# An attention and mixture-of-experts kernel: a fifth tile's own pad, five first-row sums ahead of the last tile, second rows fetched by single token tiles

## The chip, the cores and the metric

The kernel runs on one core of one Trainium2 chip. The metric is the device time in microseconds (us), as the median of several runs. Engines are called PE (TensorE matmul; PEld is its weight load), DVE (VectorE), ACT (ScalarE), POOL (GpSimd) and SP (SyncE). SPq, POOLq and so on are the sequencers that feed them. L313 is line 313 of the kernel before.

## The reference, cut to what matters

```python
x = x + xattn(layernorm(x), ctx)          # x: (4, 512, 512), operands rounded to an fp8 grid
ln = layernorm(x)
topk_w, topk_idx = top_k(softmax(ln @ Wr), 2)
topk_w = topk_w / sum(topk_w)
for i in range(8):                        # eight experts, F = 512
    w_i = sum(topk_w * (topk_idx == i))
    output += w_i * ((silu(ln @ Wg[i]) * (ln @ Wu[i])) @ Wd[i])
x = x + output
```

There are 2048 tokens (16 token tiles of 128 rows). Each goes to two of eight experts, so there are 4096 expert rows.

## The kernel before, in words

**First part (to about 140 us).** The attention is computed batch by batch. Each token's row, with its layernorm factors, is scattered by indirect DMAs of POOL into a DRAM array `grouped`, in which each expert has a region of its own. The last tile of an expert is partly empty, and a "pad" (a DMA of 128 zero rows, 260 KB, from the tile `zero`) is written behind the last row of each expert.

**Second part (140 to 485 us).** The tiles of `grouped` are worked on in order, expert by expert. With the reference's inputs there are 36 tiles, numbered 0 to 35 here: experts 0 to 7 have 5, 4, 4, 5, 4, 5, 5 and 4. Tiles 0 and 1 (`EARLY = 2`) are started while the last tokens are still routed. For each tile SP loads 128 rows (`load_rows`), ACT normalises them (`normalise_rows`, which sets `rows_ready`), PE turns them (`turn_rows`), multiplies by the gate and up weights (`gate_up`, 24 matmuls), then by the down weights (`down`, 12 matmuls). ACT copies the product to `yt` (`result`), and SP stores it to the DRAM array `results` (`store_result`, and in the loop `rows_and_result`). On PE the order of one step is `turn_rows(t)`, `down(t-2)`, `turn_hid(t-1)`, `gate_up(t)`. On ACT it is: wait until DVE has made `hid` of tile t-1, `normalise_rows(t)`, `silu(t-1)`, `high_rows(t)`, `result(t-2)`, `high_hid(t-1)`, and `result` first waits until the result before it has been stored. Each engine runs its own program in order; the number of tiles is read from a table `tab` at run time, so the loops have a part for the tiles beyond 32 (`tiles_of`) and a fixed part.

**Where the pads stand.** SP's program at the start of the second part is: the pad of tile 2's expert, `load_rows(2)`, the pad of tile 3's expert, `load_rows(3)`, then the pads of experts 0 to 4 (`PADS_BY_SP = 5`), `store_result(0)`, a wait for all pads, and the loop, whose first step is `load_rows(4)`. POOL issues the pads of experts 5 to 7 once rows 3 are loaded, between the load of expert 1's gate weights and that of its up weights. So tile 4, the fifth, is the first that waits for all pads. The pad is one call:

```python
sp.dma_start(grouped[ds(pad, P), :], zero[:, :]).then_inc(done, 16)
```

**Weights.** POOL loads each expert's three matrices (1 MB each: `Wg`, `Wu`, `Wd`) and splits each into a high and a low part in `wsplit`. Two raw buffers alternate.

**Third part (from about 430 us).** Each token's two result rows are fetched from `results` by indirect DMAs of POOL, one per token tile (256 KB): first the rows of the lower-numbered expert ("low", "first rows") for all 16 token tiles, then those of the higher-numbered ("high", "second rows"). Before each pair of token tiles POOL waits until as many result tiles have been stored as the table entry `T_ROWS` of the pair's second token tile says. DVE adds `wmix * row` to the token tile, once for low, once for high, for 12 of the 16 token tiles (0, 2, 4, 6 and 8 to 15); SP stores each sum to the output. PE and ACT do the other four (`MIXED_BY_PE`).

DVE's program per tile is `gate(t)` (`hid`, which PE's `turn_hid` needs), `low_rows(t+1)`, `low_hid(t)`. Its mixing begins after the last tile, as low 0, then low n+1 and high n in turn.

Of the kernel before, what the change touches and what calls it, by code (L numbers as in the profile page):

```python
# [34 lines left out]
EARLY = 2  # L35
NTILE = (TOPK * B * S + E * (P - 1)) // P + EARLY
NENTRY = NTILE + 1
NFULL = TOPK * B * S // P
# [1 line left out]
NCLEAR = NFULL - 6  # L40

FIRST_TILES = TB * 2
PADS_BY_SP = 5

PAIR = 2

MIXED_BY_PE = (1, 3, 5, 7)

T_PAR, T_WREADY, T_ROW, T_PAD, T_FREE, T_LAST, T_TILES, T_ROWS, T_END = (
    0, 48, 96, 144, 152, 160, 162, 163, 195)

BITS = 4
# [32 lines left out]
def xattn_moe(nc, x, ctx_in, Wr, Wg, Wu, Wd, out):  # L87
    with ExitStack() as ctx:
# [3 lines left out]
        def sem(name):  # L92
            return ctx.enter_context(nc.semaphore(name))
# [25 lines left out]
        zero = sb("zero", [P, DW], F32)  # L119
# [50 lines left out]
        tab = sb("tab", [P, T_END], I32)  # L170
# [28 lines left out]
        ps_upto, ps_ident = ps[7][:, 0:2 * NT], ps[3][:, 0:P]  # L199
# [19 lines left out]
        grouped = nc.dram_tensor("grouped", [ZROW + P, DW], F32, kind="Internal").ap()  # L219
# [27 lines left out]
        w_split, w_first_two, w_ready = sem("w_split"), sem("w_first_two"), sem("w_ready")  # L247
        w_high = sem("w_high")
        early_cleared, early_shift = sem("early_cleared"), sem("early_shift")
        counts_done, first_padded, second_padded = sem("counts_done"), sem("first_padded"), sem("second_padded")  # L250
        padded_pool = sem("padded_pool")
        rows_known, dve_h = sem("rows_known"), sem("dve_h")
        diag_ready, rows_mixed, row_moved = sem("diag_ready"), sem("rows_mixed"), sem("row_moved")
        ident_turned = sem("ident_turned")
# [1 line left out]
        padded, rows_loaded, rows_ready = sem("padded"), sem("rows_loaded"), sem("rows_ready")  # L256
# [3 lines left out]
        tiles_done, yt_ready, yt_stored = sem("tiles_done"), sem("yt_ready"), sem("yt_stored")  # L260
# [26 lines left out]
        def table_value(eng, column, low, high=NTILE):  # L287
            return eng.value_load(tab[0:1, column:column + 1], min_val=low, max_val=high)

        def tile_numbers(eng):  # L290

            tiles_ = table_value(eng, T_TILES, NFULL)

            def begin(b, least):
                bits_below = (1 << b) - 1
                return nc.s_assert_within((tiles_ & bits_below) + least, least, least + min(bits_below, NTILE - NFULL),
                                          skip_runtime_bounds_check_because="no more than NTILE - NFULL tiles lie beyond NFULL")

            first = [begin(b, EARLY + 1) for b in range(BITS + 1)]
            return tiles_, first, [begin(b, EARLY) for b in range(BITS + 1)]  # L300
# [10 lines left out]
        def pad_expert(eng, e, done=padded):  # L311
            pad = eng.value_load(tab[0:1, T_PAD + e:T_PAD + e + 1], min_val=0, max_val=ZROW - P)
            eng.dma_start(grouped[ds(pad, P), :], zero[:, :]).then_inc(done, 16)  # L313

        block = ctx.enter_context(nc.Block())

# [1 line left out]
        def _(sp):  # L318
# [51 lines left out]
            pad_tile(EARLY, first_padded)  # L370
            for parity in scattered[2]:
                sp.wait_ge(parity, 16 * (NT - EARLY_TILES))
            sp.wait_ge(first_padded, 16)
# [11 lines left out]
            pad_tile(EARLY + 1, second_padded)  # L385
            sp.wait_ge(results_cleared, 16)
            sp.wait_ge(second_padded, 16)
            sp.wait_ge(rows_ready, EARLY + 1)
            load_rows(EARLY + 1)
            for e in range(PADS_BY_SP):  # L390
                pad_expert(sp, e)
            store_result(0)
            numbers = tile_numbers(sp)
            sp.wait_ge(padded, 16 * (PADS_BY_SP + 1))
            sp.wait_ge(padded_pool, 16 * (E - PADS_BY_SP))

            def rows_and_result(t, p):

# [3 lines left out]
                sp.dma_start(results[ds(p * P - P, P), :], yt[:, :]).then_inc(yt_stored, 16)  # L402

            def always(first, before_):
                with sp.Fori(0, NFULL - EARLY - 1) as i:
# [12 lines left out]
        def _(pool):  # L418
# [63 lines left out]
            pool.wait_ge(rows_ready, EARLY + 1)  # L482
            wait_alone(pool, w_first_two, 1)
            load_weights(1, 0, 0)
            pool.wait_ge(rows_loaded, 16 * (EARLY + 2))
            for e in range(PADS_BY_SP, E):
                pad_expert(pool, e, padded_pool)
            wait_alone(pool, w_ready, 1)
            load_weights(1, 1, 1)
            pool.wait_ge(mix_ready, 1)  # L490
# [30 lines left out]
            def fetch(i, which, buf, fetched):  # L521
                nc.gpsimd.indirect_dma_start(  # L522
                    buf, None, results[:, :],
                    bass.IndirectOffsetOnAxis(ap=yrow_i[:, i, which:which + 1], axis=0)).then_inc(fetched, 16)

            pool.wait_ge(rows_known, 1)
            for which, buf, fetched in ((0, low_of, fetched_low), (1, high_of, fetched_high)):
                for g in range(NT // PAIR):

                    tiles = table_value(pool, T_ROWS + NT * which + PAIR * g + PAIR - 1, 1)  # L530
                    wait_alone(pool, yt_stored, tiles * 16)
                    for i in range(PAIR * g, PAIR * g + PAIR):
                        fetch(i, which, buf(i), fetched[g])


        @block.scalar
# [253 lines left out]
        def _(dve):  # L790
# [346 lines left out]
            def rows_by_tile():  # L1137

                h = Chain(dve, dve_h, 4, 0)
# [7 lines left out]
                V.tensor_tensor(tab[:, T_ROWS:T_ROWS + 2 * NT].rearrange("p (c i) -> p c i", c=2),  # L1149
                                ps_upto.rearrange("p (c i) -> p c i", c=2),  # L1150
                                upto[:, E - 3:E - 1].unsqueeze(2).broadcast_to([P, 2, NT]), ALU.add).then_inc(rows_known, 1)
                h.close()

            def weight_diagonals():
# [51 lines left out]
            def tile(t, p):  # L1206
                gate(t)
                low_rows(t + 1)
                low_hid(t)

            def always(first, before_):
                tile(first, before_)
                rows_by_tile()
                tile(first + 1, before_ + 1)
                dve.wait_ge(mix_ready, 1)
                weight_diagonals()
                with dve.Fori(2, NFULL - EARLY - 1) as i:
                    tile(first + i, before_ + i)

            tile(EARLY, EARLY - 1)  # L1220
            tiles_of(dve, tile, always, *tile_numbers(dve))
# [5 lines left out]
            def mix_low(i):  # L1227
                dve.wait_ge(fetched_low[i // PAIR], 16 * PAIR)
                mix(low_of(i), i, 0, low_mixed)

            def mix_high(n, i):
                dve.wait_ge(low_mixed, n + 1)
                dve.wait_ge(fetched_high[i // PAIR], 16 * PAIR)
                mix(high_of(i), i, 1, row_ready)

            mix_low(mixed_by_dve[0])
            for n, i in enumerate(mixed_by_dve):
                if n + 1 < len(mixed_by_dve):
                    mix_low(mixed_by_dve[n + 1])
                mix_high(n, i)  # L1240


        @block.tensor
# [333 lines left out]
```

## Time and profile before

| what | value |
|---|---|
| median of 3 runs | 510.39 us (508.28 to 510.44) |
| the profiled execution, its own time | 509.62 us |
| its span, first to last instruction | 508.1 us |
| PE busy | 458.7 us (90%) |
| PEld busy | 348.8 us (69%) |
| DVE, ACT, POOL busy | 237.0, 216.9, 232.4 us |
| mean granted clock of TensorE | 0.976 |

The shares of busy time are means over the three parts. A busy engine bounds only the part in which the others wait for it, so the idle places of PE and the stretch behind its last matmul are what to look for.

### The profile page before, as it was taken

How to read it: one execution, taken by the hardware profiler on the slowest of the kernel's cores; microseconds unless marked ns; L12 is line 12 of the kernel's file. 1: busy time of each engine (PE TensorE's matmuls, PEld its weight loads, DVE VectorE, ACT ScalarE, POOL GpSimd, SP SyncE). 2: the span in 40 equal slices, each digit the busy share in tenths (PEclk: the TensorE clock that was granted, in tenths of full speed). 3: DMA queues.
4: the chain of work that ended last, by engine and by line, in shares of the span. 5: the costliest groups of instructions: out<-in, count | busy, mean ns of one | idle time of the engine just before them, and what ended most of it. 6: DMA issues, size and time to landing. Idle time of an engine off the chain costs nothing.

```text
span 508.1 us, 8473 instructions
## 1 busy us (share of the span) xinstructions
PE 458.7 (90%) x2153; PEld 348.8 (69%) x2154; DVE 237.0 (47%) x446; ACT 216.9 (43%) x446; POOL 232.4 (46%) x152
## 2 busy tenths in 40 slices
PE   2079997999989899999999999999999999999890
PEld 1055555556678678888888888888888888888640
DVE  6999999896977122243122122221221222212265
ACT  1597999883535133323223233232232332322310
POOL 1100000746761891971962860592682098524161
PEclk9999999997989989999999999999999999999997
DMA  8729500305565863443452452165165142754378
GB/s 296 284 70 376 176 0 2 152 18 208 191 240 162 315 226 124 143 156 124 157 163 106 145 193 78 60 204 169 42 217 156 42 145 74 218 178 137 117 262 298
DMA packets 32980, 81.60 MB, mean 161 GB/s; under 512 B 3840, under 2 KB 3840, under 8 KB 32960
## 3 DMA queue, kind: packets, MB, share of 16 engines
q0 software_dynamic: 11888, 42.88, 25.3%
q1 hardware_dynamic: 20496, 37.44, 22.0%
q10 hardware_dynamic: 576, 1.05, 0.5%
q8 instruction: 8, 0.13, 0.1%
q14 instruction: 12, 0.10, 0.1%
HBM read 51.81 MB, written 29.54 MB: 160 GB/s over the span
## 4 chain that ended last, share of the span: by engine, by line
PE 70%; DVE 15%; DMA 7%; issue 3%; ACT 1%; SPq 1%; POOLq 1%; POOL 1%; DVEq 0%; ACTq 0%
PE ps L1362 54%; PE ps L1295 7%; PE ps L1352 3%; PE ps L1395 3%; DMA grouped<-zero 2%; PE ps L1322 2%; DVE stats L882 2%; DVE xn L851 1%; DMA first_slot<-results,yrow_i 1%; DMA x<-in_x_dram 1%; DVE xn L853 1%; DMA rows<-grouped 1%; DVE cmaxp L829 1%; DVE x L901 1%; DVE slot_i L947 1%
## 5 line engine op out<-in xcount | busy, mean ns | idle before, releaser
L1362 PE MATMUL ps<-wsplit,rT 128*128 (+1 forms) x864 | 211.5, 400 | 0.4 <-DVE rT L967 0.4
L1362 PEld LDWEIGHTS ps<-wsplit,rT 128*128 128x128 f32 x864 | 160.4, 189 | 36.6 <-DVE rT L967 0.6
L1362 PE MATMUL ps<-wsplit,hT 128*128 (+1 forms) x432 | 111.1, 406 | 2.0 <-DVE hT L977 1.6
L448 POOL TENSOR_TENSOR wsplit<-wraw,wsplit 128x2048 fp32r<-128x2048 f32 x22 | 101.2, 4602 | 1.8
L1362 PEld LDWEIGHTS ps<-wsplit,hT 128*128 128x128 f32 x432 | 79.6, 191 | 18.9 <-issue 2.4
L973 DVE TENSOR_TENSOR hid<-ps,sg 128x512 f32<-128x512 f32 x36 | 24.9, 692 | 137.1 <-PE ps L1362 133.9
L446 POOL TENSOR_SCALAR wsplit<-wraw 128x2048 fp32r<-128x2048 f32 x22 | 42.2, 1920 | 100.1 <-PE ps L1362 92.1
L464 POOL DMA_INDIRECT grouped<-x,slot_i x32 | 34.7, 1086 | 86.1 <-DVE x L916 76.4
L977 DVE TENSOR_TENSOR hT<-ps,hT 128x512 fp32r<-128x512 f32 x36 | 24.9, 692 | 97.2 <-ACT hT L629 97.2
L1295 PE MATMUL ps<-cT,xT 128*128 128x512 f32 x128 | 63.5, 644 | 0.9 <-ACT xT L598 0.9
L620 ACT ACTIVATE rT<-ps 128x512 fp32r<-128x512 f32 x37 | 22.1, 598 | 90.5 <-PE ps L1352 90.5
L636 ACT ACTIVATE yt<-ps 128x512 f32<-128x512 f32 x36 | 21.5, 598 | 88.2 <-PE ps L1362 82.0
L1295 PEld LDWEIGHTS ps<-cT,xT 128*128 128x128 f32 x128 | 25.2, 207 | 28.4 <-issue 26.8
L625 ACT ACTIVATE sg<-ps 128x512 f32<-128x512 f32 x36 | 21.5, 597 | 51.1 <-PE ps L1362 51.1
L615 ACT ACTIVATE rown<-rows 128x512 f32<-128x512 f32 x37 | 30.2, 818 | 4.2 <-DMA rows<-grouped 4.2
L967 DVE TENSOR_TENSOR rT<-ps,rT 128x512 fp32r<-128x512 f32 x37 | 25.6, 691 | 10.3 <-ACT rT L620 10.2
L522 POOL DMA_INDIRECT first_slot<-results,yrow_i x16 | 15.8, 988 | 22.7 <-DMA results<-yt 19.0
L1352 PE MATMUL ps<-ident,rown 128*128 128x128 f32 x148 | 22.3, 273 | 2.3 <-ACT rown L615 2.3
L1352 PEld LDWEIGHTS ps<-ident,rown 128*128 128x128 f32 x148 | 18.2, 140 | 7.5 <-ACT rown L615 2.7
L1395 PE MATMUL ps<-ident,hid 128*128 128x128 f32 x144 | 21.6, 273 | 0.3 <-DVE hid L973 0.3
L629 ACT ACTIVATE hT<-ps 128x512 fp32r<-128x512 f32 x36 | 21.4, 593 | 0.4 <-PE ps L1395 0.4
L1395 PEld LDWEIGHTS ps<-ident,hid 128*128 128x128 f32 x144 | 17.8, 140 | 5.3 <-DVE hid L973 0.6
(186 smaller groups left out, 457.1 us busy)
## 6 DMA issues: line engine op xcount, KB each, us to landing
rows<-grouped SPq DMA_DIRECT2D x37, 260.0 KB, 2.7
results<-yt SPq DMA_DIRECT2D x36, 256.0 KB, 2.7
wraw<-in_L_ffn_Wg_dram POOLq DMA_DIRECT2D x8, 1024.0 KB, 5.7
wraw<-in_L_ffn_Wu_dram POOLq DMA_DIRECT2D x8, 1024.0 KB, 5.9
wraw<-in_L_ffn_Wd_dram POOLq DMA_DIRECT2D x8, 1024.0 KB, 5.8
x<-in_x_dram SPq DMA_DIRECT2D x8, 512.0 KB, 9.1
results<-zero SPq DMA_DIRECT2D x1, 3840.0 KB, 15.6
out_dram<-x SPq DMA_DIRECT2D x12, 256.0 KB, 4.0
```

Source lines behind the costliest of these rows:

```text
L446: nc.gpsimd.tensor_scalar(high, wraw[:, stage, :, :], 1.0, 1.0, ALU.mult, ALU.mult).then_inc(w_split, 1)
L448: nc.gpsimd.tensor_tensor(low, wraw[:, stage, :, :], high.bitcast(F32), ALU.subtract).then_inc((w_split, w_first_two, w_ready)[m], 1)
L464: nc.gpsimd.indirect_dma_start(grouped[:, :], bass.IndirectOffsetOnAxis(ap=slot_i[:, c, t:t + 1], axis=0), x1[:, t, :], None).then_inc(sca ...
L615: nc.scalar.activation(rown[:, :], rows[:, 0:D], ACT.Identity, bias=rows[:, C_NMR:C_NMR + 1], scale=rows[:, C_RSTD:C_RSTD + 1]).then_inc(r ...
L620: nc.scalar.activation(rT[:, 0, :, :], ps_rT[:, :].rearrange("p (k c) -> p k c", c=P), ACT.Copy).then_inc(rT_high, 1)
L967: V.tensor_tensor(rT[:, 1, :, :], ps_rT[:, :].rearrange("p (k c) -> p k c", c=P), rT[:, 0, :, :].bitcast(F32), ALU.subtract).then_inc(rT_l ...
L973: V.tensor_tensor(hid[:, :], ps_u[:, :], sg[:, :], ALU.mult).then_inc(hid_ready, 1)
L977: V.tensor_tensor(hT[:, 1, :, :], ps_hT[:, :].rearrange("p (k c) -> p k c", c=P), hT[:, 0, :, :].bitcast(F32), ALU.subtract).then_inc(hT_l ...
L1295: last = nc.tensor.matmul(ps_at[j % 2][:, :], xT[:, j, k, :], cT[:, b % 2, k, :], start=(k == 0), stop=(k == KC - 1))
L1352: last = nc.tensor.transpose(ps_rT[:, k * P:(k + 1) * P], rown[:, k * P:(k + 1) * P], ident[:, :])
L1362: last = nc.tensor.matmul(bank[:, :], xT_[:, xp, k, :], w(wp, k), start=(k == 0 and xp + wp == 0), stop=(k == KC - 1 and xp == 1))
L1395: last = nc.tensor.transpose(ps_hT[:, k * P:(k + 1) * P], hid[:, k * P:(k + 1) * P], ident[:, :])
```

## The change

Four things are changed.

1. SP issues a third single pad, for the expert of tile 4 (`pad_tile(EARLY + 2, own_padded[2])`), then `store_result(0)`, waits for that pad, and calls `load_rows(4)` ahead of the loop.
2. The pads of all eight experts are then issued by SP, after a wait until rows 4 are loaded, followed by `store_result(1)`. The loop begins one step later, with `load_rows(5)`, behind the wait for all pads. POOL issues no pads and has no wait for `rows_loaded` any more.
3. DVE does five low sums (token tiles 0, 2, 4, 6, 8) before its last tile; behind it come three high sums (0, 2, 4), the other seven low sums, and the other nine high sums. So that a low sum ahead of the last tile can't wait for the last tile's own result, the table entries for low rows are limited to all tiles but the last, with two more small DVE operations in `rows_by_tile`.
4. For the high rows POOL waits before each single token tile, by that tile's own entry. DVE and PE still wait for both fetches of a pair.

```diff
-PADS_BY_SP = 5
+LOW_AHEAD, HIGH_AHEAD = 5, 3
...
             load_rows(EARLY + 1)
-            for e in range(PADS_BY_SP):
+            pad_tile(EARLY + 2, own_padded[2])
+            store_result(0)
+            sp.wait_ge(own_padded[2], 16)
+            sp.wait_ge(rows_ready, EARLY + 2)
+            load_rows(EARLY + 2)
+
+            sp.wait_ge(rows_loaded, 16 * (EARLY + 3))
+            for e in range(E):
                 pad_expert(sp, e)
-            store_result(0)
-            numbers = tile_numbers(sp)
-            sp.wait_ge(padded, 16 * (PADS_BY_SP + 1))
-            sp.wait_ge(padded_pool, 16 * (E - PADS_BY_SP))
+            store_result(1)
+            numbers = tile_numbers(sp, EARLY + 2)
+            sp.wait_ge(padded, 16 * (E + 1))
...
             load_weights(1, 0, 0)
-            pool.wait_ge(rows_loaded, 16 * (EARLY + 2))
-            for e in range(PADS_BY_SP, E):
-                pad_expert(pool, e, padded_pool)
             wait_alone(pool, w_ready, 1)
             load_weights(1, 1, 1)
...
-                    tiles = table_value(pool, T_ROWS + NT * which + PAIR * g + PAIR - 1, 1)
-                    wait_alone(pool, yt_stored, tiles * 16)
-                    for i in range(PAIR * g, PAIR * g + PAIR):
-                        fetch(i, which, buf(i), fetched[g])
+                    step = 1 if which else PAIR
+                    for i in range(PAIR * g, PAIR * g + PAIR, step):
+                        tiles = table_value(pool, T_ROWS + NT * which + i + step - 1, 1)
+                        wait_alone(pool, yt_stored, tiles * 16)
+                        for j in range(i, i + step):
+                            fetch(j, which, buf(j), fetched[g])
...
-                with dve.Fori(2, NFULL - EARLY - 1) as i:
+                with dve.Fori(2, NFULL - EARLY - 2) as i:
                     tile(first + i, before_ + i)
+                for n in range(LOW_AHEAD):
+                    mix_low(n)
+                tile(first + (NFULL - EARLY - 2), before_ + (NFULL - EARLY - 2))
...
-            mix_low(mixed_by_dve[0])
-            for n, i in enumerate(mixed_by_dve):
-                if n + 1 < len(mixed_by_dve):
-                    mix_low(mixed_by_dve[n + 1])
-                mix_high(n, i)
+            for n in range(HIGH_AHEAD):
+                mix_high(n)
+            for n in range(LOW_AHEAD, len(mixed_by_dve)):
+                mix_low(n)
+            for n in range(HIGH_AHEAD, len(mixed_by_dve)):
+                mix_high(n)
```

## Rows read from the trace of the kernel before

**Rows 1.** The page, first part: busy time, share of the span, instructions.

```profile
PE 458.7 (90%) x2153; PEld 348.8 (69%) x2154; DVE 237.0 (47%) x446; ACT 216.9 (43%) x446; POOL 232.4 (46%) x152
```

**Rows 2.** Timeline of PE: start, us, engine, line, operation, tiles, count.

```profile
170.06 5.86 PE L1362 MATMUL ps<-wsplit,rT 128*128 x24
...
184.01 5.84 PE L1362 MATMUL ps<-wsplit,rT 128*128 x24
189.68 0.60 PE L1352 MATMUL ps<-ident,rown 128*128 128x128 f32 x4
...
193.27 5.83 PE L1362 MATMUL ps<-wsplit,rT 128*128 x24
```

**Rows 3.** Chain of waits: start, us, engine or DMA.

```profile
156.01 2.06 DMA grouped<-zero
...
166.50 6.07 DMA grouped<-zero
174.60 2.75 DMA rows<-grouped
...
178.23 0.66 PE ps L1352 x4
179.22 4.60 PE ps L1362 x12
```

**Rows 4.** Windows: length, busy PE, PEld, DVE, ACT, POOL; clock, DMA share, GB/s.

```profile
170.00:184.00 14.00, 11.35 (x45) 8.70 (x45) 2.07 (x3) 3.04 (x6) 12.63 (x6) 0.88 0.73 245
```

**Rows 5.** Chain of waits, end of the kernel.

```profile
497.16 6.80 DMA first_slot<-results,yrow_i
```

**Rows 6.** Timeline of DVE around the last tile.

```profile
476.83 0.69 DVE L973 TENSOR_TENSOR hid<-ps,sg 128x512 f32<-128x512 f32 x1 [4.22 <-PE ps L1362]
...
504.05 1.41 DVE L1224 SCALAR_TENSOR_TENSOR x<-first_slot,wmix,x 128x512 f32<-128x512 f32 x2 [0.41 <-DMA first_slot<-results,yrow_i]
```

**Rows 7.** Timeline of POOL: its weight loads; in brackets the idle time before.

```profile
158.45 0.81 POOL L439 DMA_DIRECT2D wraw<-in_L_ffn_Wg_dram  x1 [7.55 <-ACT rown L615]
...
175.12 0.82 POOL L439 DMA_DIRECT2D wraw<-in_L_ffn_Wd_dram  x1 [0.63 <-POOL wsplit L448]
...
183.11 0.79 POOL L439 DMA_DIRECT2D wraw<-in_L_ffn_Wg_dram  x1 [0.60 <-POOL wsplit L448]
```

**Rows 8.** DMA issues between 12 and 15 us: KB, us to landing.

```profile
wraw<-in_L_ffn_Wu_dram POOLq DMA_DIRECT2D x1, 1024.0 KB, 9.4
```

**Rows 9.** Timeline of SP's queue, 150 to 170 us.

```profile
154.24 0.36 SPq L377 DMA_DIRECT2D rows<-grouped  x1
...
158.85 0.35 SPq L377 DMA_DIRECT2D rows<-grouped  x1
159.96 5.83 SPq L313 DMA_DIRECT2D grouped<-zero  x5
165.84 0.67 SPq L381 DMA_DIRECT2D results<-yt  x1
```

**Rows 10.** DMA issues between 158.5 and 160.1 us: KB, us to landing.

```profile
wraw<-in_L_ffn_Wg_dram POOLq DMA_DIRECT2D x1, 1024.0 KB, 7.7
rows<-grouped SPq DMA_DIRECT2D x1, 260.0 KB, 3.2
grouped<-zero SPq DMA_DIRECT2D x1, 260.0 KB, 6.6
```

**Rows 11.** DMA queues' traffic, 162 to 164 us: packets, MB, share of engines.

```profile
q0 software_dynamic: 146, 0.60, 93.5%
```

**Rows 12.** Line 377, 186 to 187 us: landing of the row load issued at 186.67.

```profile
DMA to landing us min/median/max: 3.7/3.7/3.7
```

**Rows 13.** Timeline of POOL: first and last fetch behind the last store.

```profile
490.46 1.21 POOL L522 DMA_INDIRECT first_slot<-results,yrow_i  x1 [1.90 <-DMA results<-yt]
...
497.16 0.95 POOL L522 DMA_INDIRECT first_slot<-results,yrow_i  x1 [0.30 <-issue]
```

**Rows 14.** DMA issues between 490 and 499 us: KB, median us to landing.

```profile
first_slot<-results,yrow_i POOLq DMA_INDIRECT x6, 5.8
```

More of the change, by code:

```diff
@@ L249, in xattn_moe @@
         early_cleared, early_shift = sem("early_cleared"), sem("early_shift")
-        counts_done, first_padded, second_padded = sem("counts_done"), sem("first_padded"), sem("second_padded")
-        padded_pool = sem("padded_pool")
+        counts_done, own_padded = sem("counts_done"), [sem(f"own_padded{i}") for i in range(3)]
         rows_known, dve_h = sem("rows_known"), sem("dve_h")
@@ L288, in table_value, with tile_numbers @@
             return eng.value_load(tab[0:1, column:column + 1], min_val=low, max_val=high)
-        def tile_numbers(eng):
+        def tile_numbers(eng, done=EARLY + 1):
             tiles_ = table_value(eng, T_TILES, NFULL)
@@ L297, in begin @@
                                           skip_runtime_bounds_check_because="no more than NTILE - NFULL tiles lie beyond NFULL")
-            first = [begin(b, EARLY + 1) for b in range(BITS + 1)]
-            return tiles_, first, [begin(b, EARLY) for b in range(BITS + 1)]
+            first = [begin(b, done) for b in range(BITS + 1)]
+            return tiles_, first, [begin(b, done - 1) for b in range(BITS + 1)]
         def tiles_of(eng, tile, always, tiles_, first, before_):
@@ L309, in tiles_of, with pad_expert @@
             always(first[BITS], before_[BITS])
-        def pad_expert(eng, e, done=padded):
+        def pad_expert(eng, e):
             pad = eng.value_load(tab[0:1, T_PAD + e:T_PAD + e + 1], min_val=0, max_val=ZROW - P)
-            eng.dma_start(grouped[ds(pad, P), :], zero[:, :]).then_inc(done, 16)
+            eng.dma_start(grouped[ds(pad, P), :], zero[:, :]).then_inc(padded, 16)
         block = ctx.enter_context(nc.Block())
@@ L369, in _ @@
             sp.wait_ge(table_ready, 1)
-            pad_tile(EARLY, first_padded)
+            pad_tile(EARLY, own_padded[0])
             for parity in scattered[2]:
                 sp.wait_ge(parity, 16 * (NT - EARLY_TILES))
-            sp.wait_ge(first_padded, 16)
+            sp.wait_ge(own_padded[0], 16)
             def load_rows(t):
@@ L384, in _ @@
             load_rows(EARLY)
-            pad_tile(EARLY + 1, second_padded)
+            pad_tile(EARLY + 1, own_padded[1])
             sp.wait_ge(results_cleared, 16)
-            sp.wait_ge(second_padded, 16)
+            sp.wait_ge(own_padded[1], 16)
             sp.wait_ge(rows_ready, EARLY + 1)
             load_rows(EARLY + 1)
-            for e in range(PADS_BY_SP):
+            pad_tile(EARLY + 2, own_padded[2])
[5 more added lines that the diff above has]
+            for e in range(E):
                 pad_expert(sp, e)
-            store_result(0)
-            numbers = tile_numbers(sp)
-            sp.wait_ge(padded, 16 * (PADS_BY_SP + 1))
-            sp.wait_ge(padded_pool, 16 * (E - PADS_BY_SP))
+            store_result(1)
+            numbers = tile_numbers(sp, EARLY + 2)
+            sp.wait_ge(padded, 16 * (E + 1))
             def rows_and_result(t, p):
@@ L404, in always @@
             def always(first, before_):
-                with sp.Fori(0, NFULL - EARLY - 1) as i:
+                with sp.Fori(0, NFULL - EARLY - 2) as i:
                     rows_and_result(first + i, before_ + i)
@@ L1137, in rows_by_tile @@
             def rows_by_tile():
-                h = Chain(dve, dve_h, 4, 0)
+                h = Chain(dve, dve_h, 6, 0)
                 h.link(V.tensor_tensor(upto_tile.rearrange("p (c i) j -> p c i j", c=2),
@@ L1148, in rows_by_tile @@
                 h.link(V.tensor_reduce(ps_upto, upto_tile, AX_X, ALU.add))
-                V.tensor_tensor(tab[:, T_ROWS:T_ROWS + 2 * NT].rearrange("p (c i) -> p c i", c=2),
-                                ps_upto.rearrange("p (c i) -> p c i", c=2),
-                                upto[:, E - 3:E - 1].unsqueeze(2).broadcast_to([P, 2, NT]), ALU.add).then_inc(rows_known, 1)
+                h.link(V.tensor_tensor(ps_upto.rearrange("p (c i) -> p c i", c=2), ps_upto.rearrange("p (c i) -> p c i", c=2),
+                                       upto[:, E - 3:E - 1].unsqueeze(2).broadcast_to([P, 2, NT]), ALU.add))
+                h.link(V.scalar_tensor_tensor(ps_upto[:, 0:NT], upto[:, E - 1:E].broadcast_to([P, NT]), -1.0,
+                                              ps_upto[:, 0:NT], ALU.add, ALU.min))
+                V.tensor_copy(tab[:, T_ROWS:T_ROWS + 2 * NT], ps_upto).then_inc(rows_known, 1)
                 h.close()
@@ L1216, in always @@
                 weight_diagonals()
-                with dve.Fori(2, NFULL - EARLY - 1) as i:
+                with dve.Fori(2, NFULL - EARLY - 2) as i:
                     tile(first + i, before_ + i)
-            tile(EARLY, EARLY - 1)
-            tiles_of(dve, tile, always, *tile_numbers(dve))
+                for n in range(LOW_AHEAD):
+                    mix_low(n)
+                tile(first + (NFULL - EARLY - 2), before_ + (NFULL - EARLY - 2))
             def mix(buf, i, which, done):
@@ L1225, in mix, with mix_low, mix_high @@
                                        ALU.mult, ALU.add).then_inc(done, 1)
-            def mix_low(i):
+            def mix_low(n):
+                i = mixed_by_dve[n]
                 dve.wait_ge(fetched_low[i // PAIR], 16 * PAIR)
                 mix(low_of(i), i, 0, low_mixed)
-            def mix_high(n, i):
+            def mix_high(n):
+                i = mixed_by_dve[n]
                 dve.wait_ge(low_mixed, n + 1)
@@ L1234, in mix_high @@
                 mix(high_of(i), i, 1, row_ready)
-            mix_low(mixed_by_dve[0])
-            for n, i in enumerate(mixed_by_dve):
-                if n + 1 < len(mixed_by_dve):
-                    mix_low(mixed_by_dve[n + 1])
-                mix_high(n, i)
+            tile(EARLY, EARLY - 1)
+            tiles_of(dve, tile, always, *tile_numbers(dve))
+            for n in range(HIGH_AHEAD):
[4 more added lines that the diff above has]
+                mix_high(n)
         @block.tensor
```

## The prediction

> **What bounds the kernel now.** I read the page's busy shares first: PE is busy for 90% of the span [rows 1], so an edit pays only where PE stands idle between 150 and 485 us, or behind PE's last matmul. PE's timeline then gives the beat: from one `gate_up` to the next is 9.26 us (184.01 to 193.27), and `turn_rows` comes 5.67 us after a `gate_up` starts [rows 2]. One step breaks the beat: from 170.06 to 184.01 is 13.95 us, 4.69 too many. The chain of waits says why [rows 3]: a pad issued at 166.50 lands at 172.57, only then does SP issue `load_rows(4)`, at 174.60 (2.03 of its own instructions), rows land at 177.35, and PE turns them at 178.23, 0.88 later. On the beat that turn would stand at 170.06 + 5.67 = 175.73, so 2.50 us are idle. The rest, 2.19, lies behind it: from the turn to the next `gate_up` takes 5.78 instead of 3.59 (189.68 to 193.27), because the 12 `down` matmuls last 4.60 us and not some 3.0, in a stretch whose granted clock is 0.88 [rows 2, 3, 4]. All pads are thus a toll of 4.69 us on tile 4. The second place is the end: the last fetch is issued at 497.16 and lands at 503.96 [rows 5], the last two sums run 504.05 to 505.46 [rows 6], and the last store and its landing end the span at 508.1.
>
> **Tile 4 in the new order.** What is removed from its path is the wait for eight pads. Step by step:
>
> - POOL. Its two waits of before (rows 3 loaded, then three pads) are gone, so expert 1's `Wu` load moves from 167.10 to right behind the `Wg` load. The `Wg` load occupies POOL for 0.81 [rows 7], and with the wait between them that makes 158.45 + 0.81 + 0.15 = 159.4. Two megabytes are now on their way at once. The only other pair issued back to back stands near 13 us, and its second load landed after 9.4 us [rows 8], so this one lands near 159.4 + 9.4 = 168.8.
> - SP. `load_rows(3)` stays at 158.85. The next single pad follows a row load by 156.01 - 154.24 = 1.77 [rows 3, 9]: 160.62. `store_result(0)` follows at about 161.1.
> - The pad of tile 4. The pad issued at 159.96 took 6.6 us and landed at 166.56, 0.4 after the `Wg` load (158.45 + 7.7 = 166.15) [rows 10]; between 162 and 164 the software queue, that is POOL's, moved 0.60 MB and had 93.5% of the DMA engines, and SP's queue, though two pads were waiting in it, moved nothing [rows 11]. I read this as: SP's transfers stand still until POOL's weight load is through. Now there are two loads, so the pad lands 0.4 after the second: 169.2. The other bound is a quiet pad, 2.06 [rows 3]: 162.7. I take the late value, because the row is of this very place.
> - `load_rows(4)`: from a landed pad to the row load took 158.85 - 158.07 = 0.78 [rows 3, 9]: issued 170.0, landed after 2.75 [rows 3] at 172.7. ACT is done with it at 173.6, PE wants it at 175.73. So tile 4 is on the beat, and the whole 4.69 is won here. `result(1)`, which waits for `store_result(0)`, is wanted about 169.6 and may be a little late without a cost.
>
> **What is late next: tile 5.** All eight pads now stand between `load_rows(4)` and `load_rows(5)` on one queue, SP's, and wait for rows 4.
>
> - First pad 0.8 after 172.7: 173.5. Five pads of before took 5.83 us with the last one's own 0.33, so (5.83 - 0.33) / 4 = 1.37 apart [rows 9]; the first of them followed the row load of 158.85 by only 1.11. With DVE and DMA quieter I take 1.2 for the seven gaps: the last is issued at 181.9 (bounds 181.3 and 183.1). `store_result(1)` is queued behind it, at 182.3.
> - POOL's weights meanwhile: the first split waited for the late pads before; now it starts when `Wg` lands, 166.2, some 1.6 earlier, so the `Wd` load moves from 175.12 to 173.5 and expert 2's `Wg` from 183.11 to 181.5 [rows 7]. The `Wd` load holds up the middle pads until about 180; they (four or so, at 0.27 MB and some 0.39 MB per us) are through by 183.
> - The last pad lands 2.3 after its issue, 184.2 (bounds 2.06 and 6.6). SP needs 2.03 again: `load_rows(5)` at 186.3. It is issued 4.8 us behind a weight load; the one at 186.67, 3.56 behind such a load, took 3.7 [rows 7, 12], a quiet one 2.75. I take 3.2: landed 189.5, turned by PE 0.88 later, 190.4.
> - On the beat that turn would be at 175.73 + 9.26 = 184.99. PE is idle for 5.4 us, longer than the 2.50 it had before, and pays the 2.19 behind it again. `gate_up(5)` starts at 190.4 + 5.78 = 196.2, against 193.27 before: **2.9 us later**. ACT's `result(2)` waits for `store_result(1)`, landed about 185, and `high_hid(3)` behind it is wanted only by `down(3)`: covered by the same idle time. Expert 1's weights, ready at 190.5 before, are 1.6 earlier, 188.9: they would be next on the path if tile 5 were on the beat (188.6), and are not now.
>
> By the Trainium skill, page "DMA: Bandwidth & Descriptors", section "Queues, rings and completion order", each DMA engine goes round-robin over the queue rows that have work, switching at packet boundaries, so that neither queue should stand still. The row of 162 to 164 us doesn't agree. What such sharing would make of this kernel is the first rival below.
>
> **The end.** Nothing before 470 us but the shift of 2.9 changes.
>
> - Five low sums ahead of the last tile: the last two sums take 1.41 together, about 0.66 apart, so five are 3.4 us; DVE was idle for 4.22 before the last `hid` [rows 6], and their rows have been fetched long before (the low fetches begin at 430). Cost nothing; 0.8 of cover is left, and if it were gone, PE's `turn_hid`, wanted 2.9 after `hid` is made, still has its slack. Two small operations in `rows_by_tile` (0.2 each) lie in idle time of DVE of the same kind.
> - Single waits: the reference's inputs give expert 7 in the first 7, 8, 11 and 12 token tiles 222, 258, 358 and 394 rows, and it has four tiles of 128. So token tile 6 needs one result tile fewer than 7, and 10 one fewer than 11. Token tile 10 then goes out before the last store has landed, and five fetches instead of six stand behind it. They are (497.16 - 490.46) / 5 = 1.34 apart [rows 13], so the last is issued at 495.8.
> - Its landing: the six of before had a median of 5.8 us [rows 14], and the last took 6.8 [rows 5], because the output stores run beside them. I take 6.3 for a last one that is fifth and not sixth: 502.1, 1.9 earlier than 503.96. DVE by then has done its low sums (19 operations of 0.66 behind 481.9 instead of 24), so the end follows. Bounds: 0.7 (the whole end bound by bytes, one fetch of 0.26 MB fewer) and 2.8.
>
> **Sum.** 509.62 (own time) + 2.9 - 1.9 = 510.6. The median shown lies 0.77 above that execution, which would make 511.4; I say 510.8.
>
> **The rivals.** *Queues share* (faster). If SP's queue gets its part beside the two loads, half of the engines, the pad of tile 4 needs 0.27 / 0.19 = 1.4 us more than nothing and lands at 164.5; rows 4 at 168.6, pads from 169.4 to 177.8, the last landed at 180.2, rows 5 issued 182.2, landed 185.0, turned 185.9, 0.9 late. `gate_up(5)` at about 190.9 (3.59 to 5.78 behind that), 2.4 earlier than before: 509.62 - 2.4 - 1.9 = 505.3. For it speaks that in other stretches both queues move; against it the standstill [rows 10, 11]. It decides if the single pad lands before 166. Its time moves towards the forecast the later that is.
>
> *The last pad falls behind expert 2's weights* (slower). If the pads keep 1.37 apart, the last is issued at 183.1, and the `Wg` load of 181.5 takes the engines from about 184.5, three us after its issue. Then the pad lands 0.4 behind that load (6.0 us, at 187.5): 187.9, rows 5 issued 189.9, landed 192.7, turned 193.6, `gate_up(5)` at 199.4, 6.1 later: 509.62 + 6.1 - 1.9 = 513.8. The point from which it decides is a last pad issued after about 183.0.
>
> *The end doesn't shorten* (the change doesn't do what it says there): the 16 output stores and the fetches keep the DMA engines full, and only 0.7 is won or less. With the forecast's 2.9 that is 512.0.
>
> **How the numbers follow.** Forecast 0.50, queues share 0.25, last pad behind the weights 0.17, no shorter end 0.08. What this measurement can tell from no change is about 0.5%, 2.5 us (508 to 513). The forecast alone spans 508.6 to 512.7: its early part from 1.4 to 4.1 later, its end 1.2 to 2.5 shorter. The sharing rival lies below the line but for its late edge, the slower rival above it. Faster: 0.23 of the sharing case and 0.04 of the forecast's edge, 0.27. Slower: the 0.17 and 0.05 of edges, 0.22. The same: 0.51. For 8 in 10 the range takes in most of both: 504.8 to 514.0.
>
> **What the profile after would show.** The `Wu` load of expert 1 near 159.4 instead of 167.10. The single pad at 160.6, landing near 169 (before 166: the sharing rival). PE's turn of tile 4 on the beat, at 175.7. An idle place of PE of some 5 us before the turn of tile 5, near 190. Eight pads on SP's queue, 173.5 to 182. DVE's five low sums just before the last `hid`, with that `hid` on time. POOL with five fetches behind the last store's landing, and 16.6 us, not 18.5, from there (489.7) to the end of the span. The prediction is wrong if the single pad is early, if the gaps of the pads are not near 1.2, or if the end's fetches land no earlier.

## The result, and the profile after

The changed kernel takes 517.43 us (516.0 to 519.99, 4 runs) against 509.81 us (508.28 to 510.44, 4 runs): a ratio of 1.0159, 95% interval 1.0105 to 1.0214. It is slower by 7.6 us, on the side of the forecast's rival and beyond the stated range of 504.8 to 514.0. The profiled execution took 516.04 us, with a span of 514.4 against 508.1.

The timeline of PE in the changed kernel, in the columns of [rows 2]:

```profile
159.58 5.86 PE L1379 MATMUL ps<-wsplit,rT 128*128 x24
...
168.86 5.83 PE L1379 MATMUL ps<-wsplit,rT 128*128 x24
174.53 0.60 PE L1369 MATMUL ps<-ident,rown 128*128 128x128 f32 x4
...
178.52 5.87 PE L1379 MATMUL ps<-wsplit,rT 128*128 x24 [0.17 <-issue]
195.30 1.12 PE L1369 MATMUL ps<-ident,rown 128*128 128x128 f32 x4 [10.91 <-ACT rown L623]
196.29 4.27 PE L1379 MATMUL ps<-wsplit,hT 128*128 x12
...
200.76 5.83 PE L1379 MATMUL ps<-wsplit,rT 128*128 x24
```

Two things stand out. Tile 4 is on the beat: its turn at 174.53 is 5.67 behind the `gate_up` of 168.86, where it was 8.17 before (170.06 to 178.23 [rows 2, 3]). And tile 5 isn't: its turn waits for 10.91 us, and `gate_up(5)` starts at 200.76 instead of 193.27, 7.49 later. This execution stands 1.20 ahead of the other one at `gate_up(3)` (168.86 against 170.06), so from there to `gate_up(5)` the change costs 8.69. The chain of waits of the changed kernel shows what it waits for, where [rows 3] showed a pad and rows 4:

```profile
155.12 2.06 DMA grouped<-zero
...
159.76 7.94 DMA grouped<-zero
...
168.47 2.49 DMA rows<-grouped
...
180.59 6.90 DMA grouped<-zero
...
189.44 4.97 DMA rows<-grouped
194.44 0.82 ACT rown L623
...
195.30 1.12 PE ps L1369 x4
```

Four DMAs of 260 KB each make the path: the single pad (7.94), rows 4 (2.49), the last of eight pads (6.90) and rows 5 (4.97). A pad with nothing beside it takes 2.06. The queues' timelines name the company of the slow ones. SP (compare [rows 9]):

```profile
157.96 0.35 SPq L379 DMA_DIRECT2D rows<-grouped  x1
159.76 0.35 SPq L368 DMA_DIRECT2D grouped<-zero  x1
160.16 0.59 SPq L383 DMA_DIRECT2D results<-yt  x1
168.47 0.36 SPq L379 DMA_DIRECT2D rows<-grouped  x1
171.69 9.23 SPq L315 DMA_DIRECT2D grouped<-zero  x8
180.96 0.44 SPq L383 DMA_DIRECT2D results<-yt  x1
189.44 0.36 SPq L379 DMA_DIRECT2D rows<-grouped  x1
```

and POOL (compare [rows 7]):

```profile
157.57 0.80 POOL L447 DMA_DIRECT2D wraw<-in_L_ffn_Wg_dram  x1 [7.56 <-ACT rown L623]
158.37 0.79 POOL L447 DMA_DIRECT2D wraw<-in_L_ffn_Wu_dram  x1
...
171.84 0.81 POOL L447 DMA_DIRECT2D wraw<-in_L_ffn_Wd_dram  x1 [0.60 <-POOL wsplit L456]
...
179.87 0.79 POOL L447 DMA_DIRECT2D wraw<-in_L_ffn_Wg_dram  x1 [0.59 <-POOL wsplit L456]
...
187.82 0.79 POOL L447 DMA_DIRECT2D wraw<-in_L_ffn_Wu_dram  x1 [0.59 <-POOL wsplit L456]
```

Each slow one is issued 0.7 to 2.2 us behind a weight load: the single pad behind two (157.57, 158.37), the last pad 0.72 behind the gate weights of expert 2 (179.87), rows 5 1.62 behind its up weights (187.82). Two transfers of this part show that a very small distance is harmless: rows 3 of the changed kernel, issued at 157.96 and so 0.39 behind a load, landed in 3.2 us, while rows 4 of an experiment below, 0.48 behind one (167.09 against 166.61), took 5.1:

```profile
rows<-grouped SPq DMA_DIRECT2D x1, 260.0 KB, 3.2
...
rows<-grouped SPq DMA_DIRECT2D x1, 260.0 KB, 5.1
```

The queues' traffic between 190 and 193 us, while rows 5 are awaited, looks like [rows 11]:

```profile
q0 software_dynamic: 245, 0.97, 91.4%
q1 hardware_dynamic: 26, 0.05, 5.6%
```

The end behind the last tile, by DVE (compare [rows 6]):

```profile
484.32 0.69 DVE L981 TENSOR_TENSOR hid<-ps,sg 128x512 f32<-128x512 f32 x1 [0.92 <-PE ps L1379]
...
491.25 4.72 DVE L1236 SCALAR_TENSOR_TENSOR x<-cxq,wmix,x 128x512 f32<-128x512 f32 x7
...
510.54 1.41 DVE L1236 SCALAR_TENSOR_TENSOR x<-first_slot,wmix,x 128x512 f32<-128x512 f32 x2 [2.07 <-DMA first_slot<-results,yrow_i]
```

The five early sums cost nothing: the last `hid` is 7.49 late, like tile 5. From there to the end of the span are 30.1 us, against 31.3 before. The fetches behind the last store, by POOL (compare [rows 13]), are five, but not 1.34 apart:

```profile
497.76 0.94 POOL L527 DMA_INDIRECT first_slot<-results,yrow_i  x1 [1.63 <-DMA results<-yt]
499.76 0.94 POOL L527 DMA_INDIRECT first_slot<-results,yrow_i  x1 [1.06 <-issue]
501.17 0.94 POOL L527 DMA_INDIRECT first_slot<-results,yrow_i  x1 [0.46 <-issue]
502.52 0.94 POOL L527 DMA_INDIRECT first_slot<-results,yrow_i  x1 [0.41 <-issue]
504.36 1.07 POOL L527 DMA_INDIRECT first_slot<-results,yrow_i  x1 [0.89 <-issue]
```

On average they stand 1.65 apart, and the last is issued 20.0 us behind the last `hid`; before it was 20.3.

### The profile page after: what moved, and what is told of

It reads as the page before. It is cut to its first block, busy times and chain, and to the rows that moved or that the text cites. A ratio compares the mean times of both kernels' runs of the same rounds, so it can differ in the third digit from the quotient of the medians.

```text
span 514.4 us, 8512 instructions
## 1 busy us (share of the span) xinstructions
PE 458.4 (89%) x2153; PEld 348.7 (68%) x2154; DVE 237.3 (46%) x448; ACT 217.0 (42%) x446; POOL 231.1 (45%) x149
## 4 chain that ended last, share of the span: by engine, by line
PE 68%; DVE 15%; DMA 8%; SPq 3%; issue 3%; ACT 1%; POOLq 1%; DVEq 0%; POOL 0%; ACTq 0%
PE ps L1379 52%; PE ps L1312 6%; DMA grouped<-zero 4%; PE ps L1369 3%; PE ps L1412 3%; PE ps L1339 2%; DVE stats L890 2%; DMA rows<-grouped 1%; DVE xn L859 1%; DVE xn L861 1%; DMA first_slot<-results,yrow_i 1%; DMA x<-in_x_dram 1%; DVE cmaxp L837 1%; DVE x L909 1%; SPq L314 1%
## 5 line engine op out<-in xcount | busy, mean ns | idle before, releaser
L623 ACT ACTIVATE rown<-rows 128x512 f32<-128x512 f32 x37 | 30.2, 817 | 7.4 <-DMA rows<-grouped 7.4
L1369 PE MATMUL ps<-ident,rown 128*128 128x128 f32 x148 | 22.7, 277 | 10.9 <-ACT rown L623 10.9
```

The costliest lines, as they stand in the source:

```text
L623: nc.scalar.activation(rown[:, :], rows[:, 0:D], ACT.Identity, bias=rows[:, C_NMR:C_NMR + 1], scale=rows[:, C_RSTD:C_RSTD + 1]).then_inc(r ...
L1369: last = nc.tensor.transpose(ps_rT[:, k * P:(k + 1) * P], rown[:, k * P:(k + 1) * P], ident[:, :])
```

## The experiments

"Idle" is PE's wait ahead of the turn of tile 5 (of tile 4 where the pads are as before); "end" runs from the last `hid` to the end of the span. Both are from the profiled executions. Each ratio is to executions of the kernel before that were measured beside that kernel; their medians are 509.0 to 509.9, so a ratio and the first row of the table differ a little.

| kernel | median us | ratio to before (95%) | span | idle | end |
|---|---|---|---|---|---|
| before | 509.81 | | 508.1 | 2.3 | 31.3 |
| changed | 517.43 | 1.0159 (1.0105 to 1.0214) | 514.4 | 10.9 | 30.1 |
| end only | 509.46 | 1.0007 (0.9984 to 1.0029) | 509.4 | 3.5 | 31.4 |
| pads only | 518.27 | 1.0139 (1.0080 to 1.0198) | 517.7 | 12.1 | 30.2 |
| single waits only | 509.38 | 1.0005 (0.9976 to 1.0035) | 507.4 | 2.4 | 31.0 |
| `Wg` of expert 2 held back | 514.48 | 1.0097 (1.0068 to 1.0127) | 512.8 | 7.2 | 30.3 |
| `Wu` of expert 1 held back | 513.76 | 1.0089 (1.0058 to 1.0119) | 510.5 | 7.2 | 29.8 |
| `Wg` of expert 2 behind rows 5 | 513.54 | 1.0082 (1.0058 to 1.0105) | 511.1 | 5.4 | 30.2 |
| pads by two queues | 512.05 | 1.0071 (1.0040 to 1.0103) | 508.7 | 3.4 | 30.6 |
| four pads ahead | 509.47 | 1.0001 (0.9972 to 1.0029) | 507.5 | 3.1 | 30.8 |
| four ahead, `Wg` held back | 511.71 | 1.0048 (1.0022 to 1.0074) | 509.3 | 4.8 | 30.0 |
| four ahead, `Wg` behind rows 5 | 508.87 | 0.9994 (0.9968 to 1.0019) | 506.4 | 2.6 | 30.5 |
| pads spread over five tiles | 525.33 | 1.0332 (1.0298 to 1.0366) | 523.2 | 14.0 in three places | 30.2 |
| the same, last fetches in pairs | 527.63 | 1.0372 (1.0331 to 1.0413) | 520.5 | 12.0 in three places | 30.5 |
| four stores fewer | 509.56 | 0.9992 (0.9974 to 1.0011) | 508.1 | | 30.6 |
| one store in all | 505.94 | 0.9946 (0.9918 to 0.9974) | 502.8 | | 28.3 |

Spans of one kernel differ from run to run by 4 us and more (the changed kernel's had 514.4 to 518.4), so the places of waits are read from the traces and the gain or loss from the ratios.

**Which part costs: the end alone, the pads alone.** The end alone is the kernel before with parts 3 and 4 of the change; the pads alone is the changed kernel with the old end.

> The kernel before, with the change's two parts at the end alone: five low sums ahead of the last tile, and single waits for the high fetches. The pads stay as they were. Theory (the end helps by itself, the loss is all in the pads): in the changed kernel's trace PE is 7.49 us late at the last hid and the span is only 6.3 longer, so the end alone is 1.2 shorter: a span near 506.9, a time 0.5 to 2 below before. Rival (the end gains nothing by itself, or its doubled table reads on POOL cost as much as they win): within 0.4 of 508.1.

> The changed kernel with the end as it was before: only the pads' part of the change. Theory: tile 5 is late as in the changed kernel, 7.5 us more than before at the gate product of tile 5, and nothing gives it back: a span near 515.6, a time about 7 to 8 above before. Rival (the two parts work on each other, as the low sums ahead of the last tile might delay it): the same as the changed kernel or less, 514.4 and below.

The pads alone cost all of it (12.1 us idle, ratio 1.0139). The end alone gains nothing: the forecast's 1.9 us aren't there, nor the 1.2 that I read off the changed kernel's trace. The old end is as short as 30.2 in the kernel with pads only, and the new end as long as 31.4 in the kernel with the end only. So that difference of 1.2 doesn't come from the end's edits. Its cause stays open: the three kernels with the old pads and all output stores have 31.0 to 31.4, all others with all stores 29.8 to 30.8.

**The load in front of the last pad.** Ahead of the load of expert 2's gate weights POOL waits for all pads:

```diff
             split_weights(1, 1, 1, 1, 2)
+            pool.wait_ge(padded, 16 * (E + 1))
             load_weights(2, 0, 1)
```

> The changed kernel, where POOL waits until all pads have landed before it loads expert 2's gate weights (there is no other change). Theory (the last pad stands behind that load): the last pad, issued at 180.6, lands after 2.5 to 4 us and not after 6.9; rows of tile 5 are issued near 186 and land in under 3 us, not 5; PE's idle time falls from 10.9 to some 5; span near 509. Rival (eight pads one behind another on SP's queue are the cost, whatever POOL loads): the last pad and the span stay within 1 us, 513.5 to 515.

The chain of waits of this kernel:

```profile
182.28 3.11 DMA grouped<-zero
...
187.35 4.90 DMA rows<-grouped
```

The last pad landed in 3.11 us instead of 6.90, as the theory said. Rows 5 didn't get faster: the held-back load, now issued at 185.67, stands in front of them. So half of the expectation failed. The rival, that the last pad is slow whatever POOL loads, is out; but the run didn't yet split the idle time between the loads and the row of pads.

**The load in front of the single pad.**

```diff
+            pool.wait_ge(own_padded[2], 16)
             load_weights(1, 1, 1)
```

> The changed kernel, where POOL waits until tile 4's own pad has landed before it loads expert 1's up weights. Theory (that pad, 7.9 us, stands behind two weight loads, and the delay is handed down through rows 4 to all eight pads): the pad lands in 4 to 6.5 us, all eight pads are issued 1.5 to 3 us earlier, the last one before the load of expert 2's gate weights takes the DMA engines, so it lands by 182, and the gate product of tile 5 comes 4 to 7 us earlier: span 507.5 to 510.5. Rival (the row queue is slow by itself): the pad still takes 7 us or more, and the span stays within 1 us of 514.4.

The pad took 6.21 instead of 7.94, and `load_rows(4)` was issued at once. But `Wu` was now issued at 166.61, 0.48 ahead of rows 4 (167.09), and they took 5.13: the first of eight pads came at 172.95, where it was 171.69 in the changed kernel. What helped (idle 7.2) was that expert 2's `Wg` moved back to 182.68, behind the last pad. The time fell, but not by the path that I had given.

**Both apart.** Two calls of POOL are exchanged, so that expert 2's `Wg` load comes at 188.22, behind rows 5. Rows 6 then fall behind it and take 6.7 us, but PE has no idle time at tile 6:

```diff
-            load_weights(2, 0, 1)
             split_weights(1, 2, 1, 0, 2)
+            load_weights(2, 0, 1)
```

> The changed kernel with two calls of POOL exchanged: expert 1's down weights are split before expert 2's gate weights are loaded, so that this load comes some 7 us later, near 187, behind rows 5. Theory: with it gone from in front of both the last pad and rows 5, the last pad lands in about 3.1 us, rows 5 in under 3 us, and PE's idle time ahead of tile 5 falls from 10.9 to 4.5 to 5.5; what is left is the row of eight pads itself. Rival (rows behind many pads are slow anyway): rows 5 still take over 4 us, idle time 6.5 or more.

```profile
182.61 2.70 DMA grouped<-zero
...
187.25 2.79 DMA rows<-grouped
190.06 0.82 ACT rown L623
```

Pad and rows are quick, and the idle time is 5.44. That splits the 10.91: one half is the row of eight pads behind rows 4, the other the weight loads in front of the last pad and of rows 5. The ratio falls from 1.0159 to 1.0082, 4.2 us, and from `gate_up(3)` to `gate_up(5)` this kernel is 4.03 slower than the kernel before (27.24 against 23.21).

**The row of eight.** POOL issues the pads of experts 5 to 7 again, ahead of expert 1's `Wd` load, and SP issues five:

```diff
-            for e in range(E):
+            for e in range(5):
                 pad_expert(sp, e)
...
+            pool.wait_ge(rows_loaded, 16 * (EARLY + 3))
+            for e in range(5, E):
+                pad_expert(pool, e, padded_pool)
             load_weights(1, 2, 0)
```

> The changed kernel, but the pads of experts 5 to 7 are issued by POOL as before, after rows 4 are loaded and ahead of the load of expert 1's down weights; SP issues five. Theory (length of the row of pads, and what lands behind a weight load): the last pad of SP is issued near 176.5 and not 180.6, all are landed by 179, rows 5 are issued near 181 and lie partly behind the down weights' load: PE idle 1 to 4 us ahead of tile 5 instead of 10.9, span 504 to 508. Rival (all DMAs share the engines, so two queues issue no faster than one): idle 8 us or more, span above 511.

Idle 3.4, within the 1 to 4 expected, but the last pad was issued at 177.22 and landed at 181.31, later than expected, and the chain ends elsewhere: `store_result(1)`, issued at 177.59 behind SP's pads and 0.8 behind `Wd`, took 8.84 us to land, and ACT, waiting for it in `result(2)`, normalised rows 5 only at 187.42. Rows 5 themselves had landed at 187.10, so the store alone cost 0.3. The ratio, 1.0071, is worse than this idle time suggests: the profiled execution was the fastest of six. In the next kernel SP issues the pads of experts 1 to 4 while the single pad is on its way, ahead of rows 4, and four behind:

```diff
             store_result(0)
+            for e in range(1, 5):
+                pad_expert(sp, e)
             sp.wait_ge(own_padded[2], 16)
...
-            for e in range(E):
+            for e in (0, 5, 6, 7):
                 pad_expert(sp, e)
```

> The changed kernel with the pads of experts 1 to 4 issued while tile 4's own pad is on its way, ahead of rows 4; behind rows 4 stand only four (experts 0, 5, 6, 7). Theory (what costs is how many pads stand between rows 4 and rows 5, and what lands behind a weight load): the last pad is issued near 176.5 instead of 180.6, before the load of expert 2's gate weights, and lands by 180; rows 5 follow near 182, PE idle ahead of tile 5 0 to 3 us instead of 10.9; tile 4 may be late by 0 to 2 us, since its rows now stand behind four pads. Span 503 to 508, at best a little faster than the kernel before. Rival (the bytes of all pads and weights must pass in this stretch anyhow, wherever the pads stand): the idle time moves to tile 4, and the two together stay above 7 us, span above 510.

> As the kernel with four pads ahead, and POOL also waits for all pads before it loads expert 2's gate weights. Theory: the last pad is landed before that load starts in either, so the wait is short and the span within 1.5 us of the kernel with four pads ahead. Rival (that load still delays rows 5 there): 2 to 4 us shorter than without the wait.

> Four pads ahead of rows 4 and four behind, with the same exchange on POOL. Theory: rows 5, issued near 183 as without the exchange, land in 2.7 us and not 3.6, PE's idle time ahead of tile 5 is 2 to 2.5 us instead of 3.1 (and above the kernel before's 2.3 at most a little): the span is 506 to 507.5. Rival (the later load of expert 2's weights costs elsewhere, by a second load right behind it in front of rows 6 or a store): an idle place at tile 6, or span above 508.

With four ahead, idle is 3.1 us and tile 4 is on the beat, so the kernel is as fast as before the change (1.0001), and no faster. Holding `Wg` back made rows 5 slower again (4.85), against both guesses; putting it behind rows 5 let them land in 2.82 and left 2.6 us idle, just above the 2 to 2.5 expected. Its ratio, 0.9994 (0.9968 to 1.0019), isn't clear of the kernel before. None of these beats it. Starting the pads of the experts without any wait for rows 4 wasn't tried.

**Spreading the pads.** Each of tiles 5 to 9 gets a pad of its own, and two experts' pads follow in each of four steps:

```diff
+            pad_tile(EARLY + 3, own_padded[3])
             store_result(1)
...
+            for k in range(SPREAD + 1):        # SPREAD, PER_STEP = 4, 2
+                t = EARLY + 2 + k
+                if k == 0:
+                    sp.wait_ge(own_padded[3], 16)
+                sp.wait_ge(padded, 16 * (1 + PER_STEP * k))
+                sp.wait_ge(rows_ready, t + 1)
+                load_rows(t + 1)
+                if k < SPREAD:
+                    sp.wait_ge(rows_loaded, 16 * (t + 2))
+                    pad_tile(t + 2, own_padded[4 + k])
+                    sp.wait_ge(own_padded[4 + k], 16)
+                    for e in range(PER_STEP * k, PER_STEP * (k + 1)):
+                        pad_expert(sp, e)
+                store_result(t - 2)
```

> The changed kernel with the pads of the eight experts spread: SP gives each of tiles 5 to 9 a pad of its own ahead of its rows, and issues two experts' pads in each of the four steps after rows 5, each time waiting for them before the next rows. Theory (the toll is that all pads stand between two row loads): no step of PE is idle for over 1.5 us between 155 us and the last tile; the gate product of tile 5 comes near 188 to 190 and not at 200.8; span 501.5 to 504.5, so 4 to 7 faster than before. Rival (each pad step waits long enough behind a weight load to make its own rows late): the idle time comes back in pieces of 2 to 5 us at tiles 6 to 9, span 506 to 514.

> The kernel with spread pads, and the last four high fetches waiting in pairs again (four table reads fewer in the stretch where they lie on POOL's path; no fetch needs a later tile by it). Theory (the end is bound by the bytes that the DMA engines move, 94 to 97% busy for 17 us behind the last matmul in every run so far, at about 330 GB/s): the end, from the last hid to the end of the span, stays within 0.7 of the kernel with spread pads, though the fetches are issued up to 1 us earlier. Rival (POOL's table reads, 1.65 us from fetch to fetch and not 1.34, ate the win of the single waits): the end is 1 to 1.5 shorter.

Tile 5 is on the beat (its turn at 184.64 is 5.67 behind the `gate_up` of 178.97): with one pad instead of eight between rows 4 and rows 5 it isn't late. But the rival's outcome came, and worse than its figures: each step now holds three round trips in a row (rows landed, own pad landed, two pads landed), each of 2 to 7 us. SP's waits for them sum to 45 us, and PE waits three times, 4.5, 7.7 and 1.8. The second kernel's end is the same as the first's within 0.3, so nothing is seen of the four saved table reads.

**The end.** Three kernels ask what bounds it. In two of them output rows are left out: first the four stores of token tiles 1, 3, 5 and 7, then all stores but that of the last token tile.

> The kernel before with the single waits of the high fetches alone. Theory (the fetches behind the last store are fewer by one, but further apart, 1.65 and not 1.34): the last fetch is issued 19.8 to 20.6 after the last hid, as in the kernel before (20.3), and the time is within 0.3% of before. Rival (the single waits win and the new order of the sums loses): the last fetch is issued 18.8 to 19.3 after it and the kernel is 0.2 to 0.4% faster than before.

> The kernel before without the four output stores that ACT issues (token tiles 1, 3, 5 and 7 aren't written to the output; their sums are still made): 1.05 MB fewer at the end, none of it awaited by a fetch or by DVE. Theory (the end is bound by bytes): at 330 GB/s that is 3.2 us, so the end from the last hid shortens from 31.3 by 2 to 3.5. Rival (the end is bound by POOL's issue of fetches, 1.34 apart, and their latency): it shortens by under 0.7.

> The kernel before, with one output store in all, that of the last token tile (the other fifteen aren't written; all sums are made). With four stores fewer the end became only 0.6 shorter, so bytes alone aren't its bound. Theory now (stores beside them slow the fetches, so that each takes 5 to 7 us instead of 3.5): the six last fetches land in 4 us or less each, 1.25 apart, and the end shortens by 2.5 to 4 from 31.3. Rival (the fetches' own row of six, issued 1.3 apart on one queue, is what takes the time): landing stays at 5.5 us or more for the last, the end shortens by under 1.5.

The single waits alone give no gain: the last fetch is issued 20.8 behind the last `hid` (497.20 less 476.38), for the four gaps behind the last store are 1.8 on average. Four stores fewer leave the time as it was (0.9992); the end of their trace is 0.6 shorter, which isn't clear of the spread of ends, and not 3.2, what their bytes would take at 330 GB/s. In the 17 us from 13 us behind the last `hid` on, the DMA share fell from 0.93 (343 GB/s) to 0.82 (287 GB/s) instead: a share of 0.93 wasn't a bound by bytes. Without stores beside them, six fetches between 487 and 496 us had a median of 3.7 us (in the kernel before: [rows 14]), and the end is 3.0 shorter:

```profile
first_slot<-results,yrow_i POOLq DMA_INDIRECT x6, 3.7
```

The time is 0.54% shorter, 2.8 us, clear of noise. So the output stores slow the fetches; spread evenly over the fifteen that is 0.2 us of the end per store, an estimate. Why POOL's gaps grow from 1.34 to 1.65 or 1.8 with single waits isn't settled: fewer table reads didn't close them.

## Why the prediction was wrong, step by step

- *Tile 4 comes on the beat, and the 4.69 is won.* Its turn is on the beat, and 4.29 is won: `gate_up(4)` comes 9.66 behind `gate_up(3)`, where it was 13.95. `Wu` came 0.80 behind `Wg`, rows 4 took 2.49 (forecast 2.75), and the single pad, held up, took 7.94 (8.6). But the reading behind that figure, that SP's transfers stand still until POOL's load is through, is wrong: `Wu` took 10.98 and landed at 169.35, and the pad landed 1.65 ahead of it, not 0.4 behind. The standstill took only the first part of the load (last section).
- *Tile 5 is late next.* The mechanism is right: eight pads on one queue, behind rows 4. The gaps of the pads, taken at 1.2, were 1.27.
- **The step that failed: "The last pad lands 2.3 after its issue".** It took 6.90. The prediction held the last pad clear of expert 2's `Wg` load, and said so in its rival: that decides only if the pad is issued 1.5 us behind the load or later. Measured, 0.72 behind was enough. The load's place was off too: it came at 179.87, 3.2 earlier than before and not 1.6. Of this 0.9 is the earlier start of the whole execution, and 0.8 that expert 1's `Wg` landed after 6.9 and not 7.7, so that POOL's first split started at 164.63. The rival "the last pad falls behind expert 2's weights" is what happened, at 7.5 instead of 6.1.
- *Rows 5 land in 3.2.* They took 4.97. The late pad had pushed their issue to 189.44, behind the next load, expert 2's `Wu` at 187.82. One standstill handed the path to the next; this second one stood in no case of the prediction.
- *PE is idle for 5.4, `gate_up(5)` 2.9 late.* It was 10.91 and 7.49, or 8.69 counted from `gate_up(3)`. With the weight loads out of the way the runs gave 5.44 and 4.03, so the idle term that was mis-sized is the weight loads', 5.5 us, and not the row of pads. The 1.1 from 2.9 to 4.03 are the 0.2 by which `gate_up(4)` missed the beat there, 0.2 by which the turn was later than the idle time says, and 0.7 behind the turn, where the forecast had 2.19 and the trace 2.87.
- *The end is 1.9 shorter.* It isn't, by the ratio of the end alone; what failed is the last fetch "issued at 495.8", 1.34 apart: 19.0 behind the last `hid` was forecast and 20.0 came. The early sums were free, as said. The rival without a shorter end was right on this term alone.
- *Queues share.* Not as the rival had it, with half of the engines from the start: the single pad landed near 167.7, not before 166. Yet the two queues did share from 164 us on (last section).

The range left out what came because its slower edge took one standstill, where two came in a row, and the end's gain, which wasn't there, was subtracted in every case but one.

## What to carry to other kernels

Where a path is made of short transfers that wait for one another, look for each one's issue time and the last big load on another queue before it: here a 260 KB transfer took 2.1 to 2.8 us alone and 4.4 to 8.5 when issued 0.7 to 2.2 us behind a 1 MB load, and the one that was late met the next load as well. Freeing an engine of a wait moves its loads earlier, into other work's path; removing POOL's three pads did that here, and exchanging two of its calls gave back half of PE's idle time. Moving the wait by one tile, or cutting it into many round trips, won nothing here.

## What the runs showed of the hardware

**Two queues.** Beside a 1 MB weight load of POOL, SP's transfers first stand still and then share. The traffic of the changed kernel from 161 to 163.5 us, and from 164 to 167.5 us, while the single pad of 159.76 is awaited:

```profile
q0 software_dynamic: 216, 0.86, 102.4%
...
q0 software_dynamic: 222, 0.90, 67.3%
q1 hardware_dynamic: 203, 0.39, 29.2%
```

The last pad's case has the sharing too (184 to 187 us: 60.6% and 36.7%), that of rows 5 the standstill (190 to 192.5 us: 96.1% and nothing). The Trainium skill says in "DMA: Bandwidth & Descriptors", "Queues, rings and completion order", that each DMA engine goes round the queue rows that have work and changes only between packets. The stretch from 164 us agrees with it, 222 packets to 203 as the profile counts them, and the one from 161 us doesn't; why the load is alone at first stays open.

**Where a standstill begins.** In all traces kept here, between 150 and 485 us, twelve row loads or pads were issued 0.11 to 0.41 us behind a weight load with nothing else of SP's and no earlier load on its way; they took 2.1 to 3.3 us. Thirteen were issued 0.44 to 0.57 behind one; they took 4.9 to 5.3, but for one of 3.7. The forecast had put the last pad 0.4 behind the load (181.9 and 181.5), at that very edge; it came 0.72 behind.

**The clock.** PE stood idle from 184.4 us. The granted clock was 1.00 (2.4 GHz) from 186 to 188 us, 0.50 (1.2 GHz) from 190 to 198 us, and 1.00 again from 200 us, with PE at work since 195.3. The 12 matmuls behind the wait took 4.27 us and not 3.04.
